# Two cross-attention and feed-forward layers on one core: keys and first queries of the second attention moved into the expert loop, GpSimd's preparations cut into small pieces

## The chip, the cores and the metric

The kernel runs on one core of a Trainium2 chip. The metric is the device time of one execution in microseconds (us); three runs of the kernel before took 1207.14, 1207.85 and 1209.04 us, so the median is 1207.85 us. Lower is better.

The core has a matrix engine (TensorE, PE in the rows; its weight loads are PEld), VectorE (DVE), ScalarE (ACT), GpSimd (POOL) and a queue for transfers (SyncE, SP). Each engine works through its own list of instructions in order, and waits between engines are semaphores. The matrix engine reads its operands from the on-chip memory SBUF and writes into PSUM, 8 banks of 512 float32 columns per partition.

## The reference

The input `x` is 32 x 64 = 2048 tokens of 128 features, and the context is 2048 rows of 96 features. Four residual blocks follow one another, each on a layer-normed `x`:

```python
x = x + L0_xattn(layernorm(x), ctx)   # 8 heads of 128; softmax(q k^T * 1.5 * 128**-0.5) v, one batch of 2048 tokens
x = x + L0_ffn(layernorm(x))          # 16 experts of width 64, 4 chosen by 2 of 4 groups, plus a shared expert of 128
x = x + L1_xattn(layernorm(x), ctx)   # 32 batches of 64 tokens, 16 heads of width 8, then relu MLP 128-256-128
x = x + L1_ffn(layernorm(x))          # ternary weights, x / (rms + eps), 128-512-128, exact gelu
```

In the second attention `q = x Wq + bq`, `k = y Wk + bk`, `v = y Wv + bv`, and each batch has its own 64 keys. The keys depend on the context alone, not on `x`.

## The kernel before

Tokens are worked in NC = 4 chunks of 512 (4 tiles of 128). Almost every product is done with three matmuls on rounded high and low parts (`mm3`): for that an operand is copied to a rounded "high" (mostly on ScalarE) and the difference is formed as "low" (VectorE or GpSimd). The order of the work on each engine is written out by hand in Python loops, and the counts on semaphores are constants.

**First attention.** 8 heads x 4 query chunks make 32 blocks. In a block the matrix engine forms scores against 16 key tiles in 8 pairs, ScalarE writes two exponentials per pair (`exps`), and the low part of the probabilities is a subtraction `p_low`: GpSimd does it for pairs 0 and 1 (`POOL_LOW = 2`), VectorE for pairs 2 to 7 (L912). Beside them VectorE reduces the row maxima of the next block (`max_block`, L897), without which the matrix engine may not overwrite the bank (L1434). In the first head VectorE also layer-norms chunks 2 and 3 (`ln_stats`, `ln_scale` with L858, `ln_low`). In `pool_body` (L474) GpSimd has, behind its two subtractions of each block of heads 0 and 1, one lump of preparation: constants and the selection matrix `sel` (`later_constants`), the split of seven weight matrices into high and low parts (`split_weights`, L455 and L457), each loaded into one staging buffer by SyncE once the former has been split, and the ternary weights (`ternary_weights`).

**Expert loop.** `U = NC * FT` = 4 x 9 = 36 units; a unit u is one 128-wide slice of the hidden layer for one chunk. On the matrix engine (L1522) an iteration issues `hidden(u)` (6 matmuls), `coefs(u)` (1, none in every ninth unit) and `moe_y(u - 2)` (3). On ScalarE it is `silu(u)` and then `moe_high(u - 1)` (L692 to L709), on VectorE `moe_act(u)` (two products), and the low part of `act` is formed by GpSimd (L515; every ninth unit and the last two by VectorE). `moe_y` adds up in bank 6 for even chunks and 7 for odd ones. The other of these two banks serves what is put in between: the values of the second attention (`V_AT`, L1395), routing coefficients, and `turn_back`, which transposes a finished chunk back so that VectorE can add it to `x` (`add_back`, L1091).

**Second attention, before.** Behind the loop the matrix engine turns back the last chunk, makes all keys (L1556), transposes four normed chunks (`ln_turn(3, n)`) and projects the queries of chunk 0; ScalarE copies, and VectorE and GpSimd mask the keys into four copies per batch (L1136, L522). Then come NU = 16 units of two batches: `scores1(u)` on the matrix engine (L1580), `soft1(u)` on VectorE (maximum L1143, subtraction L1146), `exp1(u)` on ScalarE (L735), `sums1(u)` on VectorE one unit later, the normalization on GpSimd (L537), and three units later (`U1_LAG = 3`) on the matrix engine the transposes of the probabilities and their products with the values (`probs_turn`, `values1`, L1595), with a copy of the transposes by ScalarE in between (`turn_out`). In the order of ScalarE's list `turn_out(u - 3)` stands ahead of `exp1(u)`:

```python
for v in values_units(u):
    turn_out(v)
if u < NU and u != U1_LAG:
    exp1(u)
```

In iteration 3 `values_units` returns units 0 and 1 together, and queries 1 to 3 are projected there at once.

Of the kernel before, what the change touches and what calls it, by code (L numbers as in the profile page):

```python
# [13 lines left out]
def two_layer_xattn_ffn(nc: bass.Bass, t, out):  # L14
# [39 lines left out]
    with stack:  # L54
# [118 lines left out]
        sb("attention_operands", [P, 2 * W])  # L173
        sb("attention_operands_too", [P, 2 * W - 64])
# [4 lines left out]
        kT1 = sb("kT1", [P, B, HP, M])  # L179

        qT1 = sb("qT1", [P, B, 2, M])


        UW = 4 * GU * 2 * M
        p1_own = sb("p1", [P, 2 * UW])
        p1 = [a.rearrange("p (e b g k) -> p e b g k", e=2, b=2, g=GU) for a in (
# [35 lines left out]
        kT_done, kT_copied, k0_masked, k_masked, v_done, v_copied = sems("kv1", "k k_copied k0_masked k_masked v v_copied")  # L222
# [25 lines left out]
        C_REST = 6  # L248
# [19 lines left out]
        def q1_bank(n):  # L268


            return n if n == 0 else 4 + n
# [4 lines left out]
        LN2_LAST, COEF_MORE, GATES_LAST, COEF_LAST = 4, 7, 6, 19  # L276
        V_AT = (2, 3, 8, 9, 10, 15, 16, 17)
# [37 lines left out]
        def values_bank(r):  # L315

            return 7 if V_AT[r] < FT + 2 else 6

# [19 lines left out]
        def ln_bank(k, n):  # L338

            if k == 2:  # L340
                return MX_BANK if n == 2 else Q_BANK
            return Q_BANK if k == 1 and n >= 2 else LN_BANK[k] + n
# [33 lines left out]
        def _(pool):  # L376
# [47 lines left out]
            def later_constants():  # L424
# [9 lines left out]
                pool.affine_select(out=earlier[:], in_=earlier[:], compare_op=ALU.is_gt, fill=0.0, base=0,  # L434
                                   pattern=[[1, 4], [-1, 4]], channel_multiplier=0).then_inc(c_rest, 1)
                for k, base in ((0, 0), (1, -2 * E)):
                    link(pool.memset(sel_parts[:, k], 1.0))
                    v = sel_parts[:, k].rearrange("e t (h f) -> e t h f", h=2)
                    link(pool.affine_select(out=v, in_=v, compare_op=ALU.is_equal, fill=0.0, base=base,
                                            pattern=[[-2, FT - 1], [-1, 2], [0, P // 2]], channel_multiplier=1))  # L440
                pool.tensor_tensor(sel[:], sel_parts[:, 0], sel_parts[:, 1], ALU.add).then_inc(c_rest, 1)

# [8 lines left out]
            def split_weights(k):  # L451
                name, hi, lo = to_split[k]
                n = t[name].shape[1]
                pool.wait_ge(ld_stage, 16 * (k + 1))
                pool.tensor_copy(hi, stage[:, 0:n]).then_inc(w_split, 1)  # L455
                pool.wait_ge(w_split, 2 * k + 1)
                pool.tensor_tensor(lo, stage[:, 0:n], f32(hi), ALU.subtract).then_inc(w_split, 1)  # L457

            def ternary_weights(k):

                if k:
                    pool.wait_ge(tern_done, k)
                pool.wait_ge(thr_done, 1)
                link(pool.tensor_scalar(neg_part[:], wt_raw[:, k, :], nthr[:, k:k + 1], None, ALU.is_lt))
                link(pool.tensor_scalar(wt_raw[:, k, :], wt_raw[:, k, :], thr[:, k:k + 1], None, ALU.is_gt))
                pool.tensor_tensor(wt[:, k, :], wt_raw[:, k, :], neg_part[:], ALU.subtract).then_inc(tern_done, 1)

# [6 lines left out]
            def pool_body(h, weights=None, first=False, last=False):  # L474
                for qb in range(NC):
# [16 lines left out]
                    if weights:  # L492
                        weights[qb]()

            def split_some(ks):
                return lambda: [split_weights(k) for k in ks]

            def constants_and_first_weights():
                later_constants()
                split_weights(0)  # L500

            pool_body(0, weights=[constants_and_first_weights, split_some((1,)), split_some((2,)), split_some((3,))], first=True)
            pool_body(1, weights=[split_some((4, 5)), split_some((6,)), lambda: ternary_weights(0), lambda: ternary_weights(1)])
# [15 lines left out]
            def mask_keys(n, j):  # L519

                pool.wait_ge(kT_copied, n + 1)
                pool.tensor_scalar(batches(kT1, n)[:, :, j, :], act_f[:, n].rearrange("p (b m) -> p b m", m=M),  # L522
                                   mask_pair[:, j:j + 1], None, ALU.mult).then_inc(k_masked, 1)

# [5 lines left out]
            pool.wait_ge(masks_done, 1)  # L530
            for j in range(HP):
                mask_keys(1, j)
            for u in range(NU):
                if u < 2 * HP:
                    mask_keys(2 + u // HP, u % HP)
# [15 lines left out]
        def _(act):  # L551
# [129 lines left out]

            def moe_high(u):
# [9 lines left out]
            for u in range(U + 4):  # L692
# [8 lines left out]
                if u == COEF_LAST + 1:  # L701
                    coefs_out(3)
                if u == GATES_LAST + 2:
                    route_exp(2)
                    load_function(ACT.Silu)
                if 1 <= u <= U:
                    moe_high(u - 1)
                if u >= 3 and (u - 3) % FT == FT - 1:
                    moe_out((u - 3) // FT)  # L709

            load_function(ACT.Exp)
            def k1_out(n):

                act.wait_ge(kT_done, n + 1)
                copy(act_f[:, n], ps[:, n, :]).then_inc(kT_copied, 1)

            k1_out(0)
            k1_out(1)
            for n in range(NC):
                ln_high(3, n)  # L720
            def q1_out(n):
                act.wait_ge(q1_done, n + 1)
                for r in range(2):
                    last = nc.scalar.activation(batches(qT1, n)[:, :, r, :], by_batch(q1_bank(n)), ACT.Identity,
                                                scale=mask2[:, r:r + 1], bias=bq_odd[:, r:r + 1])
                last.then_inc(q1_copied, 1)

            q1_out(0)
            k1_out(2)
            k1_out(3)  # L730

# [95 lines left out]
        def _(dve):  # L827
# [303 lines left out]
            add_back(0, NC - 1, 6 + (NC - 1) % 2)  # L1131
            ln_scale(3, NC - 1)
            for n in range(NC):
                ln_low(3, n)
            for j in range(HP):
                nc.vector.tensor_scalar(batches(kT1, 0)[:, :, j, :], act_f[:, 0].rearrange("p (b m) -> p b m", m=M),  # L1136
                                        mask_pair[:, j:j + 1], None, ALU.mult).then_inc(k0_masked, 1)

# [99 lines left out]
        def _(pe):  # L1238
# [130 lines left out]
            def moe_y(u):  # L1369
# [6 lines left out]
                if u == 2 * FT:  # L1376
                    pe.wait_ge(cT_copied, NC)
                if f == 0 and n >= 2:
# [37 lines left out]
            def pe_body(h, last_head=False, first_head=False):  # L1416
                for qb in range(NC):
                    i = h * NC + qb
                    more = not (last_head and qb == NC - 1)
                    for s in range(PAIRS):  # L1420
# [30 lines left out]
                        if not more and s == PAIRS - 1:  # L1451
                            coefs_turn(0)
                            coefs_turn(1)
                            pe.wait_ge(w_split, 2 * len(to_split))
                            pe.wait_ge(pf_done, NI * PAIRS)
# [65 lines left out]

            for u in range(U + 2):  # L1522
# [15 lines left out]
                if u in V_AT:  # L1538
# [5 lines left out]
                    if u == V_AT[5]:  # L1544
                        pe.wait_ge(x_ready, 1)
# [210 lines left out]
```

## Time and profile before

| What | Value |
|---|---|
| median of three runs | 1207.85 us |
| profiled execution, device time | 1208.53 us |
| its span, first to last instruction | 1206.8 us |
| PE busy | 1131.4 us (94%) |
| DVE busy | 869.5 us (72%) |
| ACT busy | 684.4 us (57%) |
| POOL busy | 325.7 us (27%) |
| mean granted clock of PE | 0.979 of full speed |

The shares are averages over stages. The 40 slices of the page show the matrix engine nearly full from the second slice to the thirty-fifth and at 60 to 80% in the last five, where VectorE rises instead. So the place matters: the first blocks of the first attention (about 38 to 159 us), the expert loop (about 950 to 1055 us) and the second attention (about 1055 to 1150 us) are read one by one.

### The profile page before, as it was taken

The numbers are of one execution on the slowest core, as the hardware profiler recorded it, in microseconds if no ns is written. First come the engines' busy times: TensorE is split into PE (matmuls) and PEld (weight loads), VectorE is DVE, ScalarE is ACT, GpSimd is POOL, SyncE is SP. The second block draws the span as 40 slices with busy tenths as digits, with TensorE's granted clock in tenths as the row PEclk, the third lists the DMA queues.
The fourth block names the chain that finished last, engine by engine and source line by source line (L and its number), as shares of the span: only waits on it lengthen the run. The fifth ranks groups of instructions, "written<-read, shape, count | busy, mean of one in ns | idle before, by whom it ended". The sixth has DMA issues, their size and how long they took to land.

```text
span 1206.8 us, 16034 instructions
## 1 busy us (share of the span) xinstructions
PE 1131.4 (94%) x5356; PEld 842.3 (70%) x5356; DVE 869.5 (72%) x1546; ACT 684.4 (57%) x844; POOL 325.7 (27%) x226
## 2 busy tenths in 40 slices
PE   5899999999999999999999999999999989967767
PEld 3667777777777777777777777777777667644546
DVE  5777777666677777777766667777777766778878
ACT  3555565566656555565556655556556555455655
POOL 5532221332211111111111221112111234465531
PEclk9899999999999999999999999999999999979878
DMA  6000000000000000000000000000000000000001
GB/s 169 20 21 20 3 9 2 1 1 0 0 0 0 0 0 0 0 0 0 0 0 0 0 0 0 0 0 1 1 1 1 1 1 1 1 1 2 1 1 35
DMA packets 8974, 8.75 MB, mean 7 GB/s; under 512 B 3011, under 2 KB 7686, under 8 KB 8838
## 3 DMA queue, kind: packets, MB, share of 16 engines
q1 hardware_dynamic: 4758, 6.40, 1.7%
q10 hardware_dynamic: 4176, 1.84, 0.6%
q8 instruction: 23, 0.38, 0.1%
q14 instruction: 17, 0.14, 0.0%
HBM read 7.19 MB, written 1.05 MB: 7 GB/s over the span
## 4 chain that ended last, share of the span: by engine, by line
PE 81%; DVE 13%; ACT 2%; issue 2%; DMA 1%; POOL 0%; DVEq 0%; ACTq 0%
PE ps L1243 21%; PE ps L1245 21%; PE ps L1244 21%; PE ps L1271 10%; PE ps L1513 2%; DVE max_part L897 2%; DVE p_lo L912 2%; DVE x_centred L858 1%; DVE gmax L1143 1%; PE ps L1250 1%; DVE tile_stats L839 1%; DMA ctxT<-in_ctxT_dram 1%; DVE gsum L1150 1%; PE ps L1277 1%; ACT x_centred L553 1%
## 5 line engine op out<-in xcount | busy, mean ns | idle before, releaser
L592 ACT ACTIVATE p_hi<-ps 128x1024 fp32r<-128x1024 f32 x256 | 262.8, 1026 | 366.8 <-PE ps L1245 366.8
L897 DVE TENSOR_REDUCE max_part<-ps 128x1 f32<-128x512 f32 x512 | 337.0, 685 | 86.0 <-PE ps L1271 85.9
L471 POOL TENSOR_TENSOR p_lo<-p_full,p_hi 128x1024 fp32r<-128x1024 f32 x64 | 152.1, 2397 | 686.7 <-ACT p_full L598 686.7
L598 ACT ACTIVATE p_full<-ps 128x1024 f32<-128x1024 f32 x256 | 261.0, 1019 | 0.0
L912 DVE TENSOR_TENSOR p_lo<-p_full,p_hi 128x1024 fp32r<-128x1024 f32 x192 | 240.4, 1252 | 1.0
L1271 PE MATMUL ps<-ctxT_hi,q_hi 96*128 96x512 f32 x512 | 206.7, 413 | 9.7 <-DVE max_part L897 9.2
L1243 PE MATMUL ps<-q_hi,ctxT_hi 100*128 100x512 f32 x512 | 206.4, 403 | 0.9 <-DVE q_hi L907 0.9
L1243 PE MATMUL ps<-p_hi,ctx_hi 128*97 128x512 f32 x512 | 204.9, 400 | 0.6 <-DVE p_lo L912 0.6
L1245 PE MATMUL ps<-q_hi,ctxT_lo 100*128 100x512 f32 x512 | 202.7, 396 | 0.0
L1244 PE MATMUL ps<-q_lo,ctxT_hi 100*128 100x512 f32 x512 | 202.3, 395 | 0.0
L1245 PE MATMUL ps<-p_hi,ctx_lo 128*97 128x512 f32 x512 | 201.9, 394 | 0.0
L1244 PE MATMUL ps<-p_lo,ctx_hi 128*97 128x512 f32 x512 | 201.8, 394 | 0.0
L1271 PEld LDWEIGHTS ps<-ctxT_hi,q_hi 96*128 96x128 f32 x512 | 97.1, 190 | 55.4 <-DVE max_part L897 31.5
L918 DVE RECIPROCAL recip_den<-ps 128x4 f32<-128x4 f32 x32 | 5.9, 183 | 166.2 <-PE ps L1513 166.2
L1243 PEld LDWEIGHTS ps<-q_hi,ctxT_hi 100*128 100x128 f32 x512 | 97.4, 190 | 23.6 <-DVE q_hi L907 1.2
L1244 PEld LDWEIGHTS ps<-q_lo,ctxT_hi 100*128 100x128 f32 x512 | 97.8, 191 | 21.2
L1245 PEld LDWEIGHTS ps<-q_hi,ctxT_lo 100*128 100x128 f32 x512 | 96.5, 189 | 22.3
L1243 PEld LDWEIGHTS ps<-p_hi,ctx_hi 128*97 128x97 f32 x512 | 83.7, 163 | 39.6 <-DVE p_lo L912 9.0
L1245 PEld LDWEIGHTS ps<-p_hi,ctx_lo 128*97 128x97 f32 x512 | 83.2, 163 | 35.3
L1244 PEld LDWEIGHTS ps<-p_lo,ctx_hi 128*97 128x97 f32 x512 | 84.2, 164 | 30.9
L515 POOL TENSOR_TENSOR act_lo<-act_full,act_hi 128x512 fp32r<-128x512 f32 x31 | 40.0, 1291 | 79.7 <-ACT act_hi L553 79.7
L642 ACT ACTIVATE act_gate<-ps 128x512 f32<-128x512 f32 x36 | 21.5, 597 | 47.4 <-PE ps L1245 47.3
(247 smaller groups left out, 1271.7 us busy)
## 6 DMA issues: line engine op xcount, KB each, us to landing
weight_stage<-in_w_dram SPq DMA_DIRECT2D x3, 576.0 KB, 3.4
x_tok<-in_x_dram ACTq DMA_DIRECT2D x4, 256.0 KB, 6.1
out_dram<-x_tok SPq DMA_DIRECT2D x4, 256.0 KB, 2.3
ctx_k<-in_ctx_dram ACTq DMA_DIRECT2D x1, 768.0 KB, 15.0
ctxT<-in_ctxT_dram SPq DMA_DIRECT2D x1, 768.0 KB, 9.4
wq0T<-in_wq_dram SPq DMA_DIRECT2D x1, 512.0 KB, 3.8
wo<-in_wo_dram SPq DMA_DIRECT2D x1, 512.0 KB, 11.2
wk0T<-in_wk_dram SPq DMA_DIRECT2D x1, 384.0 KB, 5.1
```

Source lines behind the costliest of these rows:

```text
L471: pool.tensor_tensor(p_lo[:, j % 4, :], p_f[:, j % 2, :], f32(p_hi[:, j % 4, :]), ALU.subtract).then_inc(pl_pool_done, 1)
L515: pool.tensor_tensor(act_lo[:, u % 4, :], act_f[:, u % 4, :], f32(act_hi[:, u % 4, :]), ALU.subtract).then_inc(alo_pool_done, 1)
L592: nc.scalar.activation(p_hi[:, j % 4, :], src, ACT.Exp, scale=SCORE0).then_inc(ph_done, 1)
L598: nc.scalar.activation(p_f[:, j % 2, :], src, ACT.Exp, scale=SCORE0).then_inc(pf_done, 1)
L642: nc.scalar.activation(act_g[:, u % 2, :], ps[:, u % 2, :], ACT.Silu).then_inc(gate_done, 1)
L897: nc.vector.reduce_max(mx_part[:, k // NC, k % NC:k % NC + 1], ps[:, max_bank(k, first), :], axis=AX).then_inc(mx_read, 1)
L912: nc.vector.tensor_tensor(p_lo[:, j % 4, :], p_f[:, j % 2, :], f32(p_hi[:, j % 4, :]), ALU.subtract).then_inc(pl_done, 1)
L1243: mm(o, l_hi, r_hi, start=start, stop=False)
L1244: mm(o, l_hi, r_lo, start=False, stop=False)
L1245: return mm(o, l_lo, r_hi, start=False, stop=stop)
L1271: mm(ps[:, max_bank(k, first), :], q_hi[0:C, i % 2, qt * P:(qt + 1) * P], ctxT_hi[0:C, kc * W:(kc + 1) * W], start=True, stop=True).then_i ...
L1513: last = mm(y_out[:, k, 0:D + 1], o_sb[:, k * P:(k + 1) * P], b_h, start=True, stop=True)
```

## The change

It makes the keys (four chunks) and the queries of chunks 0 and 1 inside the expert loop, with the layer norm's transposes of chunks 0 to 2, puts the masks of the keys on ScalarE (16 activations with a scale, in place of copies by ScalarE and products by VectorE and GpSimd), moves two groups of values (V_AT) and the last routing coefficients, and leaves chunk 3's add-back, norm and queries and chunk 2's queries to the first four iterations of the second attention. In that loop `exp1(u)` now stands ahead of `turn_out`, and units 0 and 1 are valued in iterations 3 and 4. GpSimd's preparations become a generator; in heads 0 and 1 GpSimd takes one piece each time VectorE has finished one of its six subtractions of a block. Weights of 1152 columns are split in halves of 576. The parts below stand in the order of the file: constants, GpSimd (`constants_and_weights`, `pool_body`), ScalarE (`k1_out`; its part of the expert loop, between `silu(u)` and `moe_high(u - 1)`; its part of the second attention), VectorE (second attention) and the matrix engine (expert loop).

```diff
-        C_REST = 6
+        C_REST = 5
...
-            return [0, 1] if u == U1_LAG else [u - U1_LAG] if u > U1_LAG + 1 else []
+            return [u - U1_LAG] if u >= U1_LAG else []
...
-            return n if n == 0 else 4 + n
+            return 7 if n == 0 else 6
...
-        LN2_LAST, COEF_MORE, GATES_LAST, COEF_LAST = 4, 7, 6, 19
-        V_AT = (2, 3, 8, 9, 10, 15, 16, 17)
+        LN2_LAST, COEF_MORE, GATES_LAST, COEF_LAST = 4, 7, 6, 14
+        V_AT = (2, 3, 8, 9, 10, 12, 15, 23)
+        K_AT = (16, 24, 32, 34)
+        LN3_TURN = (18, 27, 36)
+        Q1_AT = (21, 30)
+        K_BANK = (6, 7, 6, 6)
...
+            def constants_and_weights():
+                half = FT * P // 2
...
+                for k, (name, hi, lo) in enumerate(to_split):
+                    n = t[name].shape[1]
+                    parts = [slice(a, min(a + half, n)) for a in range(0, n, half)]
+                    pool.wait_ge(ld_stage, 16 * (k + 1))
+                    for part in parts:
+                        last = pool.tensor_copy(hi[:, part], stage[:, part])
+                        if part is parts[-1]:
+                            last.then_inc(w_split, 1)
+                        yield
...
+            pieces = constants_and_weights()
...
-                    if weights:
-                        weights[qb]()
+                    if beside:
+                        for j in range(POOL_LOW, PAIRS):
+                            pool.wait_ge(pl_done, (h * NC + qb) * (PAIRS - POOL_LOW) + j - POOL_LOW + 1)
+                            next(pieces, None)
...
+            pool_body(0, beside=True, first=True)
+            pool_body(1, beside=True)
...
+            def k1_out(n, part):
+                act.wait_ge(kT_done, n + 1)
...
+                for j in range(part * HP // 2, (part + 1) * HP // 2):
+                    nc.scalar.activation(batches(kT1, n)[:, :, j, :], by_batch(K_BANK[n]), ACT.Copy,
+                                         scale=mask_pair[:, j:j + 1]).then_inc(k_masked, 1)
...
+                for n in range(NC):
+                    if u in (K_AT[n] + 1, K_AT[n] + 2):
+                        k1_out(n, u - K_AT[n] - 1)
+                if u - 1 in LN3_TURN:
+                    ln_high(3, LN3_TURN.index(u - 1))
+                if u - 1 in Q1_AT:
+                    q1_out(Q1_AT.index(u - 1))
...
+                if u == U1_LAG - 1:
+                    q1_out(2)
                 if u == U1_LAG:
-                    for n in range(1, NC):
-                        q1_out(n)
+                    ln_high(3, 3)
+                if u < NU:
                     exp1(u)
+                if u == U1_LAG:
+                    q1_out(3)
                 for v in values_units(u):
                     turn_out(v)
-                if u < NU and u != U1_LAG:
-                    exp1(u)
...
+                if u == U1_LAG - 1:
+                    ln_scale(3, 3)
+                if u == U1_LAG:
+                    ln_low(3, 3)
                 if u < NU:
                     soft1(u)
+                if u == 0:
+                    add_back(0, NC - 1, 6 + (NC - 1) % 2)
...
+                if u in K_AT:
+                    n = K_AT.index(u)
+                    pe.wait_ge(*((v_copied, 7), (v_copied, 8), (x_ready, 3), (k_masked, 3 * HP))[n])
+                    mm(ps[:, K_BANK[n], :], wk1[:], chunk(ctxT[0:C + 1, :], n), start=True, stop=True).then_inc(kT_done, 1)
...
+                    if u == V_AT[7]:
+                        pe.wait_ge(x_ready, 2)
...
                 if u == COEF_LAST:
-                    pe.wait_ge(v_copied, 8)
+                    pe.wait_ge(x_ready, 1)
                     coefs_turn(3)
...
+                    pe.wait_ge(*((v_copied, 6), (q1_copied, 1), (q1_copied, 2))[(u - LN3_AT + 1) // FT])
                     turn_back(Y_copied, (u - LN3_AT + 1) // FT, 6 + (u - LN3_AT + 1) // FT % 2)
```

## Rows read from the trace of the kernel before

**Rows 1.** Busy time by stretch: us, five engines' busy us (count), granted clock, DMA.

```profile
52.00:53.00 1.00, 1.00 (x4) 0.70 (x3) 1.00 (x3) 0.00 (x0) 0.00 (x0) 0.50 0.96 387
...
67.64:99.36 31.72, 29.53 (x131) 21.18 (x130) 24.37 (x44) 17.09 (x20) 10.08 (x6) 1.00 0.06 20
...
129.53:159.15 29.62, 28.44 (x126) 20.92 (x126) 22.13 (x34) 16.50 (x19) 8.52 (x5) 1.00 0.01 3
...
159.15:187.22 28.07, 28.07 (x126) 21.11 (x126) 19.80 (x30) 16.48 (x19) 6.58 (x7) 1.00 0.03 10
```

**Rows 2.** Timeline, blocks 0, 1 and 4: start, us, engine, line, operation.

```profile
47.77 2.89 DVE L858 TENSOR_SCALAR x_centred<-x_tok,mean_var,row_scale 128x128 f32<-128x128 f32 x4
...
77.33 2.67 POOL L457 TENSOR_TENSOR expert_weights<-weight_stage,expert_weights 128x1152 fp32r<-128x1152 f32 x1
...
78.05 3.04 DVE L912 TENSOR_TENSOR p_lo<-p_full,p_hi 128x1024 fp32r<-128x1024 f32 x1
...
165.23 1.22 DVE L912 TENSOR_TENSOR p_lo<-p_full,p_hi 128x1024 fp32r<-128x1024 f32 x1
```

**Rows 3.** Timeline of PE, blocks 0 and 1: [idle before, and what ended it].

```profile
51.32 0.80 PE L1271 MATMUL ps<-ctxT_hi,q_hi 96*128 96x512 f32 x1 [2.47 <-DVE max_part L897]
...
81.74 0.50 PE L1271 MATMUL ps<-ctxT_hi,q_hi 96*128 96x512 f32 x1 [1.07 <-DVE max_part L897]
```

**Rows 4.** Timeline of the expert loop, units 30 to 33, all engines.

```profile
1038.10 0.60 ACT L642 ACTIVATE act_gate<-ps 128x512 f32<-128x512 f32 x1 [0.71 <-PE ps L1245]
...
1038.59 0.62 ACT L553 ACTIVATE act_hi<-act_full 128x512 fp32r<-128x512 f32 x1
...
1039.29 1.29 POOL L515 TENSOR_TENSOR act_lo<-act_full,act_hi 128x512 fp32r<-128x512 f32 x1 [1.01 <-ACT act_hi L553]
...
1041.12 0.40 PE L1243 MATMUL ps<-act_hi,expert_weights 128*128 128x512 f32 x1
...
1044.57 0.40 PE L1243 MATMUL ps<-xT_hi,expert_weights 128*128 128x512 f32 x1
...
1045.21 0.68 DVE L1091 TENSOR_TENSOR x_tok<-x_tok,ps 128x512 f32<-128x512 f32 x1
```

**Rows 5.** Timeline behind the expert loop: keys (PE) and queries (ACT).

```profile
1055.95 3.60 PE L1556 MATMUL ps<-ctxT,wk 97*128 97x512 f32 x8
...
1062.86 1.45 ACT L724 ACTIVATE qT<-ps,bq_by_parity,mask 128x512 f32<-128x512 f32 x2 [0.35 <-PE ps L1245]
```

**Rows 6.** Timeline from the loop's end to the fifth unit of the attention.

```profile
1053.80 0.50 PE L1243 MATMUL ps<-act_hi,expert_weights 128*128 128x512 f32 x1 [0.66 <-DVE act_lo L1085]
...
1056.15 0.69 DVE L1091 TENSOR_TENSOR x_tok<-x_tok,ps 128x512 f32<-128x512 f32 x1 [2.40 <-PE ps L1250]
...
1059.48 1.68 DVE L858 TENSOR_SCALAR x_centred<-x_tok,mean_var,row_scale 128x128 f32<-128x128 f32 x4 [1.12 <-POOL row_scale L447]
...
1068.55 1.23 DVE L1143 TENSOR_REDUCE gmax<-ps 128x16 f32<-128x1024 f32 x1 [2.18 <-PE ps L1580]
...
1088.92 1.23 DVE L1143 TENSOR_REDUCE gmax<-ps 128x16 f32<-128x1024 f32 x1 [6.58 <-PE ps L1580]
```

**Rows 7.** Timeline of the second attention, units 6 to 15.

```profile
1095.18 1.06 ACT L735 ACTIVATE ternary_raw<-ternary_raw 128x1024 f32<-128x1024 f32 x1 [1.36 <-DVE ternary_raw L1146]
...
1096.15 1.06 ACT L553 ACTIVATE x_centred<-ps 128x512 f32<-128x512 f32 x2
...
1097.62 1.14 PE L1580 MATMUL ps<-kT,qT 64*128 64x256 f32 x8
...
1098.04 1.22 DVE L1146 TENSOR_TENSOR p<-ps,gmax 128x1024 f32<-128x1024 f32 x1
...
1099.29 1.06 ACT L735 ACTIVATE p<-p 128x1024 f32<-128x1024 f32 x1 [2.08 <-DVE p L1146]
...
1126.20 1.90 PE L1580 MATMUL ps<-kT,qT 64*128 64x256 f32 x8
...
1132.21 1.23 DVE L1143 TENSOR_REDUCE gmax<-ps 128x16 f32<-128x1024 f32 x1
```

More of the change, by code:

```diff
@@ L315, in values_bank @@
         def values_bank(r):
-            return 7 if V_AT[r] < FT + 2 else 6
+            return 6 if r in (5, 6) else 7
         def coefs_bank(n):
@@ L341, in ln_bank @@
                 return MX_BANK if n == 2 else Q_BANK
+            if k == 3:
+                return 6 + n % 2
             return Q_BANK if k == 1 and n >= 2 else LN_BANK[k] + n
@@ L435, in later_constants @@
                                    pattern=[[1, 4], [-1, 4]], channel_multiplier=0).then_inc(c_rest, 1)
+                yield
+                for k, (name, hi, lo) in enumerate(to_split):
[6 more added lines that the diff above has]
+                            last.then_inc(w_split, 1)
+                        yield
+                    pool.wait_ge(w_split, 2 * k + 1)
+                    for part in parts:
+                        last = pool.tensor_tensor(lo[:, part], stage[:, part], f32(hi[:, part]), ALU.subtract)
+                        if part is parts[-1]:
+                            last.then_inc(w_split, 1)
+                        yield
+                for k in range(2):
+                    if k:
+                        pool.wait_ge(tern_done, k)
+                    pool.wait_ge(thr_done, 1)
+                    link(pool.tensor_scalar(neg_part[:], wt_raw[:, k, :], nthr[:, k:k + 1], None, ALU.is_lt))
+                    yield
+                    link(pool.tensor_scalar(wt_raw[:, k, :], wt_raw[:, k, :], thr[:, k:k + 1], None, ALU.is_gt))
+                    yield
+                    pool.tensor_tensor(wt[:, k, :], wt_raw[:, k, :], neg_part[:], ALU.subtract).then_inc(tern_done, 1)
+                    yield
                 for k, base in ((0, 0), (1, -2 * E)):
                     link(pool.memset(sel_parts[:, k], 1.0))
+                    yield
                     v = sel_parts[:, k].rearrange("e t (h f) -> e t h f", h=2)
@@ L472, in p_low, with pool_body @@
                                    ALU.subtract).then_inc(pl_pool_done, 1)
-            def pool_body(h, weights=None, first=False, last=False):
+            def pool_body(h, beside=False, first=False, last=False):
                 for qb in range(NC):
@@ L680, in _, with q1_out @@
             silu(1)
+            def k1_out(n, part):
+                act.wait_ge(kT_done, n + 1)
+                if n + part == 0:
+                    act.wait_ge(masks_done, 1)
+                for j in range(part * HP // 2, (part + 1) * HP // 2):
+                    nc.scalar.activation(batches(kT1, n)[:, :, j, :], by_batch(K_BANK[n]), ACT.Copy,
+                                         scale=mask_pair[:, j:j + 1]).then_inc(k_masked, 1)
+            def q1_out(n):
+                act.wait_ge(q1_done, n + 1)
+                for r in range(2):
+                    last = nc.scalar.activation(batches(qT1, n)[:, :, r, :], by_batch(q1_bank(n)), ACT.Identity,
+                                                scale=mask2[:, r:r + 1], bias=bq_odd[:, r:r + 1])
+                last.then_inc(q1_copied, 1)
             def moe_high(u):
@@ L707, in _ @@
                     moe_high(u - 1)
+                if u == U + 1:
+                    load_function(ACT.Exp)
                 if u >= 3 and (u - 3) % FT == FT - 1:
                     moe_out((u - 3) // FT)
[L711 to L730, printed above, removed]
             def exp1(u):
@@ L1130, in _ @@
                     ln_scale(3, n)
[L1131 to L1137, printed above, removed]
+                if u - 1 in LN3_TURN[0:2]:
+                    ln_low(3, LN3_TURN.index(u - 1))
+            ln_low(3, 2)
             def soft1(u):
@@ L1519, in _, with project1 @@
             pe_body(H0 - 1, last_head=True)
+            def project1(n):
+                pe.wait_ge(ln_lo, 2 * NC + n + 1)
+                mm3(ps[:, q1_bank(n), :], wq1_hi[:], wq1_lo[:], chunk(xT_hi, n), chunk(xT_lo, n)).then_inc(q1_done, 1)
             for u in range(U + 2):
@@ L1550, in _ @@
+                if u in LN3_TURN:
+                    n = LN3_TURN.index(u)
+                    pe.wait_ge(k_masked, (1, 2, 4)[n] * HP)
+                    ln_turn(3, n)
+                if u in Q1_AT:
+                    n = Q1_AT.index(u)
+                    pe.wait_ge(Y_copied, n + 2)
+                    project1(n)
                 if u >= LN3_AT - 1 and (u - LN3_AT + 1) % FT == 0 and u < U:
+                    pe.wait_ge(*((v_copied, 6), (q1_copied, 1), (q1_copied, 2))[(u - LN3_AT + 1) // FT])
@@ L1551, in _ @@
                     turn_back(Y_copied, (u - LN3_AT + 1) // FT, 6 + (u - LN3_AT + 1) // FT % 2)
-            turn_back(Y_copied, NC - 1, 6 + (NC - 1) % 2)
-            for n in range(NC):
-                mm(ps[:, n, :], wk1[:], chunk(ctxT[0:C + 1, :], n), start=True, stop=True).then_inc(kT_done, 1)
-            for n in range(NC):
-                ln_turn(3, n)
-            def project1(n):
-                pe.wait_ge(ln_lo, 2 * NC + n + 1 if n == 0 else 3 * NC)
-                mm3(ps[:, q1_bank(n), :], wq1_hi[:], wq1_lo[:], chunk(xT_hi, n), chunk(xT_lo, n)).then_inc(q1_done, 1)
@@ L1626, in _ @@
                     scores1(u)
+                if u == 1:
+                    turn_back(Y_copied, NC - 1, 6 + (NC - 1) % 2)
+                    project1(2)
+                if u == U1_LAG - 1:
+                    pe.wait_ge(x_ready, NC)
+                    ln_turn(3, 3)
                 if u == U1_LAG:
-                    for n in range(1, NC):
-                        project1(n)
+                    pe.wait_ge(q1_copied, 3)
+                    project1(3)
                     pe.wait_ge(q1_copied, NC)
```

72 lines of the change are left out of this document (24 added, 48 removed).

## The prediction

> **What bounds the kernel now.** I read the page's busy shares and slices first: TensorE is full for most of the span, but not in the first blocks and not in the last five slices. Then each of these stretches by its own views: busy time by stretch, the timeline of one engine, and what ended each idle time.
>
> In the first attention a block without extra work takes 28.07 us, all of it TensorE; blocks 1 and 3 take 31.72 and 29.62 [rows 1]. What is late there is VectorE: TensorE waits for a row maximum 2.47 us in block 0, 1.07 in block 1 and about as long in blocks 2 and 3 [rows 3]. VectorE is late because GpSimd holds it up: a subtraction of 1.22 us alone [rows 2] takes 3.04 when it starts at 78.05 while GpSimd's split runs from 77.33 to 80.00; it ends 1.1 us after GpSimd does. In block 0 the norm of a chunk takes 2.89 instead of about 1.1 for the same cause [rows 2].
>
> The expert loop is bound by TensorE with little slack: GpSimd's low part is ready at 1039.29 + 1.29 = 1040.58 and TensorE comes to it at 1041.12 [rows 4], 0.54 us later. Ahead of it stand ScalarE's silu (from 1038.10) and the high part (from 1038.59), back to back.
>
> Behind the loop there is a gap from the last expert product (1053.80 and two more matmuls, so 1054.5) to the first maximum at 1068.55 [rows 6], and a second one of 6.58 us ahead of unit 4 at 1088.92. From there VectorE sets the pace: 11 units to 1132.21 [rows 7] are 43.3 us, 3.94 each. TensorE waits in this stretch without harm.
>
> **Part one, GpSimd in pieces.** Each piece starts when VectorE has just ended a subtraction, and VectorE then mostly reduces maxima, the work that is not held up in these rows. The pieces are at most about half of the 2.67 us split, 1.34 us. In an undisturbed block eight pairs share 28.07 us, 3.5 each, and a subtraction lasts 1.22 [rows 1, 2], so some 2.3 us lie between two of them. So the collisions go. Block 0: the 2.47 us wait shrinks to about 0.4, another 0.3 goes, and the 3.3 us that TensorE then spent at half the granted clock (0.50, the level of 1.2 GHz [rows 1]) give back about 1.6: 4.0 us. Block 1: the subtraction is 1.82 us shorter, all in front of two waits of TensorE: 1.8. Blocks 2 and 3: one wait of 1.1 to 1.3 each: 2.7. Sum -8.5 us. Blocks 1 to 3 are longer by 7.8 us in all if block 2 stands midway between its neighbours (31.72, 29.62 against 28.07 [rows 1]), with block 0's 4.0 at most -11.8; the other bound is -3: a piece that must wait for its weights' load starts whenever that lands, and four of them (one in each of the blocks 0 to 3) could each hold a subtraction for 1.34 us. I stay near the first, as the loads have a whole gap between two subtractions.
> The row shows that the subtraction ends 1.1 us after GpSimd's instruction ends, so it waited for the rest of it [rows 2]. The Trainium skill (SBUF — State Buffer, "Who interferes with whom") says the same in stronger words: the port pair is locked for a whole instruction, whoever starts first, and the other side is fully blocked. By that rule smaller pieces do not remove the conflict but cap it, and the load-bound pieces would give back up to 5.4 us, so -3 in place of -8.5.
>
> **Part two, the expert loop grows.** On TensorE four key products at 3.60 / 4 = 0.9 us [rows 5], two queries at three matmuls and three groups of four transposes are added. From 1041.12 to 1044.57 stand 13 matmuls and one such group [rows 4], which fits 0.235 and 0.4 us; that makes 0.7 for a query, and 3.6 + 1.4 + 1.2 = 6.2 us in all, none of it hidden, since TensorE is the bound. It also meets new waits.
> - The coefficients at u = 14, values at u = 23 and keys at u = 32 wait for `add_back` of the same unit. In unit 32 now that addition runs from 1045.21 to 1045.89, while TensorE is through with the unit at 1044.57 [rows 4]: 1.4 us, three times 4.2.
> - The turn-backs of chunks 1 and 2 wait for ScalarE's two query activations, 1.45 us [rows 5] put behind silu: 0.65 us twice, 1.3.
> - The key masks, 16 activations in pairs priced as the query's two (1.4), stand between silu and the high part. The slack is 0.54, so the first pair of a chunk makes TensorE late by 0.9 to 1.2, the second by 0.2 to 0.5. Queued behind it are the high part, GpSimd's low part and `moe_y`. At the end of the loop (u = 34 to 36) nothing else is left to fill: 1.6 us. In all 5.5.
> Sum 17.2, less some 2 us of waits that the loop has today in the same units: +15 us. Bounds: 4 (the products alone, all waits covered) and 20 (every wait as above, and one spell at the low clock). What hides nothing here is TensorE itself; what was hidden before was the gap behind the loop.
>
> **Part three, the entry.** The last expert product then ends at 1054.5 + 15 = 1069.5, and the scores of unit 0 follow at once: first maximum at 1070.7 where it was 1068.55. +2.2 us. Bounds: -8.8 and +7.2, from those of the loop.
>
> **Part four, the first four units.** VectorE now also has chunk 3's add-back and statistics (1056.15 to 1058.36, 2.2 us), its norm (1.68 beside GpSimd [rows 6]) and low part (0.7 like the addition, behind a high part that ScalarE makes only after `exp1(2)`, so 1 us with the wait). From unit 0 to unit 3: 3 x 3.94, less one sum (3.94 less maximum and subtraction, 2.46: 1.5), and these 4.9: 15.2. From unit 3 to 4 TensorE still waits for all queries, and ScalarE's last ones stand behind `exp1(3)`: a round as below, plus 1.45 and transposes that can't be made ahead, about 9.5. Together 24.7, where it is 20.4 now [rows 6]: +4.3. Bounds: 0 and +7.
>
> **Part five, a new loop between the engines.** This decides the time. On ScalarE `exp1(u)` now stands ahead of `turn_out(u - 3)`, and it waits for unit u's subtraction. On TensorE `values1(u - 3)` stands behind those copies, and `scores1(u + 1)` behind `values1(u - 3)`. So scores u -> maximum -> subtraction -> exponential u -> copies -> values -> scores u + 1 is a closed round, once per unit. Before, the copies stood ahead of the exponential, so one round carried the work on by two units. The round from rows: scores end to maximum 0.1, maximum 1.23 and subtraction to the exponential's start 1.25 (1098.04 to 1099.29), from there to the next scores' start 2.44 (1095.18 over the copies at 1096.15 to 1097.62), scores 1.14 [rows 7]: 6.2 us, above VectorE's 3.94. TensorE idles 3 us in each round. A wait of 2.47 us was followed by the low clock [rows 1, 3]; then scores take 1.90 in place of 1.14 [rows 7] and the round is 7.1 with slower values. Whether every such wait lowers it, these rows don't show; I take 6.8, nearer to the low clock: 11 x (6.8 - 3.94) = +31.5 us, bounds +25 and +36. GpSimd's normalization is no part of it: it has a whole round.
>
> **Part six, the end.** The values of unit 12 come behind the last exponential instead of ahead of it, so the MLP starts later against unit 15's maximum by a copy, its values and the transposes of the next: +3 (bounds 0 and +5). The rest stays.
>
> Sum: -8.5 + 2.2 + 4.3 + 31.5 + 3 = +32.5 against the profiled execution of 1208.5 us, so 1241.0; that one stands 0.7 us above the median, which makes 1240.3, say 1240 us.
>
> **Rivals.**
> 1. VectorE stays the bound of the second attention, the forecast's opposite side. For it: ScalarE waits 1.36 and 2.08 us ahead of its exponentials today [rows 7] and that costs nothing. Its place is ScalarE's order; it decides if a round of scores to scores is below 3.94 us. Against it: the sum of the rows is 6.2, and no step of it can start early. Then parts one to four remain: -8.5 + 2.2 + 4.3 = -2.0, 1206 us; and with the expert loop at its lower bound (+4 in place of +15) -13, 1195 us. Chance 0.10: 0.07 faster, 0.03 same.
> 2. The low clock all through the round (7.1 to 7.3), the expert loop at +20, GpSimd's pieces at -3. -3 + 7.2 + 6 + 37 + 4 = +51, 1259 us. For it: 3 us of idle TensorE in every round. Against it: all three would have to meet. Chance 0.10 for above 1255.
> 3. The pieces don't do what they say: they wait for loads and push GpSimd's own subtractions, so the first blocks stay as they are. 1249 us. The rows speak against it, as GpSimd is idle for more than half of these blocks (10.08 busy of 31.72 [rows 1]). Chance 0.05.
> The forecast, a round of 6 to 7.2 us with the gain in the first blocks: 0.75, in 1228 to 1254 us.
>
> **How the numbers follow.** Rivals 2 and 3 are slower too, so slower is 0.90, faster 0.07, and same (within 0.2%, about what a measurement of this kernel can tell) 0.03. The range of 1220 to 1257 leaves out rival 1 and most of rival 2, and below 1228 it takes in an expert loop that grows by 5 or less.
>
> **What would show each step.** Blocks 1 and 3 of the first attention at about 29.9 and 28.3 us, with subtractions of 1.22 only and half splits of 1.34 us on GpSimd. In the expert loop idle time of TensorE at u = 14, 23 and 32 ended by VectorE's addition, and `moe_y` waiting for low parts behind the key masks. The first maximum of the second attention some 6 us ahead of 1068.55. From unit 4 on maxima 6 to 7 us apart, VectorE idle for 2 us or more ahead of each, ended by scores, and TensorE's products with values waiting for ScalarE's copies behind an exponential. The forecast is wrong if the maxima stay 4 us apart, and its size is off if TensorE's loop grows by much less than 15 us.

## The result, and the profile after

The changed kernel takes 1243.44 us (median of 4 runs, 1242.53 to 1244.62) against 1208.24 us of the kernel before (1207.14 to 1209.04): 1.0293 times, with a 95% interval of 1.0275 to 1.031. The profiled span is 1240.8 us against 1206.8, so +34.0 us, and it divides into stretches as follows. (Where one stretch ends and the next begins is read from the same instruction in both traces.)

| stretch | before, us | after, us | difference | predicted |
|---|---|---|---|---|
| start to the first maximum of the second attention | 1068.55 | 1061.34 | -7.2 | -6.3 |
| its units 0 to 4 | 20.37 | 25.90 | +5.5 | +4.3 |
| its units 4 to 15 | 43.29 | 77.12 | +33.8 | +31.5 |
| unit 15's maximum to the end of the span | 74.6 | 76.4 | +1.9 | +3 |

The first blocks, in busy time by stretch of the kernel after (us, busy us of five engines with counts, granted clock, DMA share, GB/s). The two stretches are blocks 1 and 2, each from one group of B_h products to the next:

```profile
63.17:93.04 29.87, 29.22 (x130) 21.19 (x128) 22.93 (x44) 17.10 (x20) 12.82 (x10) 1.00 0.10 32
93.04:121.91 28.87, 28.68 (x127) 21.11 (x126) 20.94 (x33) 16.50 (x19) 10.12 (x11) 1.00 0.05 17
```

Block 1 was 31.72 [rows 1]; block 3 is now 28.2 where it was 29.62, and block 4 keeps its 28.1. About half of the gain lies ahead of them, in block 0: the group of B_h products that ends it starts at 63.17 where it started at 67.48, 4.3 us earlier. Its norm takes 1.11 us where it took 2.89 [rows 2], and TensorE then waits 0.21 us for the row maximum where it waited 2.47 [rows 3]:

```profile
46.77 1.11 DVE L865 TENSOR_SCALAR x_centred<-x_tok,mean_var,row_scale 128x128 f32<-128x128 f32 x4
...
48.53 0.51 PE L1279 MATMUL ps<-ctxT_hi,q_hi 96*128 96x512 f32 x1 [0.21 <-DVE max_part L904]
```

The timeline of block 1 shows why it is shorter:

```profile
70.72 1.22 DVE L919 TENSOR_TENSOR p_lo<-p_full,p_hi 128x1024 fp32r<-128x1024 f32 x1
...
72.01 1.42 POOL L459 TENSOR_TENSOR expert_weights<-weight_stage,expert_weights 128x576 fp32r<-128x576 f32 x1 [0.71 <-DVE p_lo L919]
...
79.95 0.67 POOL L453 CAST expert_weights<-weight_stage 128x576 fp32r<-128x576 f32 x1 [3.49 <-DMA weight_stage<-in_w_dram]
...
85.37 1.22 DVE L919 TENSOR_TENSOR p_lo<-p_full,p_hi 128x1024 fp32r<-128x1024 f32 x1
...
86.67 1.43 POOL L459 TENSOR_TENSOR expert_weights<-weight_stage,expert_weights 128x576 fp32r<-128x576 f32 x1 [3.08 <-DVE p_lo L919]
...
87.56 1.62 DVE L919 TENSOR_TENSOR p_lo<-p_full,p_hi 128x1024 fp32r<-128x1024 f32 x1
```

At 72.01 GpSimd's half split starts just behind VectorE's subtraction and is over at 73.43, before the next one. The split of 2.67 us and the subtraction of 3.04 [rows 2] are gone; of 192 subtractions the longest is the 1.62 at 87.56.

The end of the expert loop in the kernel after (PE's bracket: idle time and what ended it):

```profile
991.01 0.66 PE L1425 MATMUL ps<-ident,spare 128*128 128x128 f32 x4 [1.75 <-DVE x_tok L1098]
...
1046.41 1.12 PE L1574 MATMUL ps<-ctxT,wk 97*128 97x512 f32 x2 [1.23 <-DVE x_tok L1098]
...
1051.97 0.50 PE L1251 MATMUL ps<-act_hi,expert_weights 128*128 128x512 f32 x1 [0.50 <-POOL act_lo L527]
...
1056.69 1.27 ACT L689 ACTIVATE kT<-ps,mask_pair 128x512 f32<-128x512 f32 x2
1056.84 0.69 DVE L1092 TENSOR_TENSOR act_lo<-act_full,act_hi 128x512 fp32r<-128x512 f32 x1 [0.88 <-ACT act_hi L554]
...
1057.59 0.50 PE L1251 MATMUL ps<-act_hi,expert_weights 128*128 128x512 f32 x1 [1.71 <-DVE act_lo L1092]
```

TensorE now waits for the additions at the coefficients and at the keys (and once, 1.23 us, at the values), and `moe_y` waits for low parts that stand behind the key masks. The last product with expert weights ends at 1060.2 instead of 1054.8, and the first maximum follows 1.1 us later, where 14 us used to lie.

Then the second attention. Busy time by stretch of the kernel after: the expert loop's last 119 us, units 0 to 4, units 4 to 15:

```profile
940.70:1060.00 119.30, 104.38 (x531) 76.72 (x529) 74.81 (x195) 64.55 (x120) 43.94 (x35) 0.99 0.00 1
1061.00:1087.00 26.00, 13.32 (x74) 8.14 (x70) 18.93 (x29) 9.55 (x14) 6.71 (x4) 0.63 0.00 0
1087.20:1164.40 77.20, 50.09 (x353) 31.11 (x354) 43.70 (x50) 26.22 (x41) 23.38 (x13) 0.65 0.00 1
```

and the same view of the kernel before for units 4 to 15:

```profile
1088.90:1132.20 43.30, 31.82 (x329) 20.14 (x326) 42.44 (x49) 24.90 (x39) 26.42 (x15) 0.96 0.01 2
```

VectorE was busy for 42.4 of 43.3 us; now it is busy for 43.7 of 77.2. It has the same work and no longer sets the pace. TensorE's work takes 50.1 us in place of 31.8, at a granted clock of 0.65 in place of 0.96. No single engine fills the stretch, so what fills it must be a round of waits, and the timeline shows it. Two rounds of the kernel after, of units 6 and 8 (the row at 1113.29 is of unit 7's round):

```profile
1101.87 1.23 DVE L1145 TENSOR_REDUCE gmax<-ps 128x16 f32<-128x1024 f32 x1 [3.11 <-PE ps L1598]
1103.13 1.22 DVE L1148 TENSOR_TENSOR p<-ps,gmax 128x1024 f32<-128x1024 f32 x1
...
1104.38 1.06 ACT L740 ACTIVATE p<-p 128x1024 f32<-128x1024 f32 x1 [5.28 <-DVE p L1148]
1105.35 1.07 ACT L554 ACTIVATE x_centred<-ps 128x512 f32<-128x512 f32 x2
...
1105.98 1.15 PE L1613 MATMUL ps<-x_centred,V 128*32 128x128 f32 x16 [3.14 <-ACT x_centred L554]
...
1107.05 2.08 PE L1598 MATMUL ps<-kT,qT 64*128 64x256 f32 x8
...
1109.18 1.23 DVE L1145 TENSOR_REDUCE gmax<-ps 128x16 f32<-128x1024 f32 x1 [3.41 <-PE ps L1598]
...
1113.29 1.14 PE L1613 MATMUL ps<-x_centred,V 128*32 128x128 f32 x16 [2.26 <-ACT x_centred L554]
...
1120.60 0.91 PE L1613 MATMUL ps<-x_centred,V 128*32 128x128 f32 x16 [2.26 <-ACT x_centred L554]
...
1121.44 1.42 PE L1598 MATMUL ps<-kT,qT 64*128 64x256 f32 x8
...
1122.90 1.23 DVE L1145 TENSOR_REDUCE gmax<-ps 128x16 f32<-128x1024 f32 x1 [2.51 <-PE ps L1598]
```

Read the start times downwards: the maximum is followed by the subtraction after 1.26 us, that by the exponential after 1.25, that by the copies of unit 3 after 0.97, those by its values after 0.63, those by the scores of unit 7 after 1.07, and those by the next maximum after 2.13. The sum is 7.31 us: each step starts on the one before it (the values on the first of the two copies). Unit 8's round, whose maximum stands at 1116.49, takes 6.41: there the values run at a granted clock of 1.00 and the scores at a mean of 0.76 (0.91 and 1.42 us), where unit 6's run at 0.50 (1.15 and 2.08 us). Seven of the eleven rounds take 7.3 us and four 6.4 to 6.6. The table of waits between 1055 and 1185 (us in total, times, longest us) says the same for the whole stretch:

```profile
DVE gmax L1145 <- PE ps L1598: 39.8, 13, 6.4
PE ps L1613 <- ACT x_centred L554: 31.9, 14, 3.1
```

VectorE waits for scores, TensorE for copies; and the copies stand behind an exponential that waits for VectorE.

### The profile page after: what moved, and what is told of

Same layout as the page of the kernel before. It is cut to its first block and busy times, and to the rows that moved or that the text cites. A ratio compares the mean times of both kernels' runs of the same rounds, so it can differ in the third digit from the quotient of the medians.

```text
span 1240.8 us, 16079 instructions
## 1 busy us (share of the span) xinstructions
PE 1145.7 (92%) x5356; PEld 847.1 (68%) x5356; DVE 858.0 (69%) x1542; ACT 691.7 (56%) x856; POOL 306.4 (25%) x221
## 5 line engine op out<-in xcount | busy, mean ns | idle before, releaser
L919 DVE TENSOR_TENSOR p_lo<-p_full,p_hi 128x1024 fp32r<-128x1024 f32 x192 | 234.2, 1220 | 1.0
```

The costliest lines, as they stand in the source:

```text
L919: nc.vector.tensor_tensor(p_lo[:, j % 4, :], p_f[:, j % 2, :], f32(p_hi[:, j % 4, :]), ALU.subtract).then_inc(pl_done, 1)
```

## The experiments

The first four ran on one chip beside the kernel before (1208.26 us), the last three on one chip beside it again (1208.31 us).

### The round opened on ScalarE

In the kernel after, `turn_out` goes ahead of `exp1` again, except in unit 3 where the last queries need the new order. All else stays.

```diff
-                if u < NU:
-                    exp1(u)
                 if u == U1_LAG:
+                    exp1(u)
                     q1_out(3)
                 for v in values_units(u):
                     turn_out(v)
+                if u < NU and u != U1_LAG:
+                    exp1(u)
```

> The changed kernel with one thing undone: ScalarE's copies of unit u-3 stand ahead of the exponential of unit u again (from unit 4 on). Theory (a closed round through five steps, once per unit): the maxima from unit 4 on are 3.9 to 4.0 us apart again instead of 7.0, 11 rounds give back 33.8 us and the end 1.9, so about 1208 us. Rival (TensorE at the low clock makes the second attention slow, whatever the order): within 5 us of 1243.

Measured: 1206.57 us (median of 10), 0.9989 times the kernel before (0.9975 to 1.0003). The order of two neighbours in one engine's list is worth 36.9 us. Busy time by stretch of this kernel, units 0 to 4 and 4 to 15, and two lines of its timeline:

```profile
1063.60:1089.50 25.90, 13.22 (x71) 7.94 (x70) 18.93 (x29) 9.24 (x13) 6.71 (x4) 0.62 0.00 0
1089.50:1133.00 43.50, 35.79 (x354) 22.69 (x355) 42.46 (x50) 26.32 (x41) 20.26 (x11) 0.91 0.01 1
```

```profile
1096.94 1.09 ACT L554 ACTIVATE x_centred<-ps 128x512 f32<-128x512 f32 x2
...
1098.43 0.73 PEld L1599 LDWEIGHTS ps<-kT,qT 64*128 64x128 f32 x8 [0.20 <-issue]
1098.44 1.13 PE L1599 MATMUL ps<-kT,qT 64*128 64x256 f32 x8
1098.66 1.23 DVE L1149 TENSOR_TENSOR p<-ps,gmax 128x1024 f32<-128x1024 f32 x1
...
1099.92 1.06 ACT L740 ACTIVATE p<-p 128x1024 f32<-128x1024 f32 x1 [1.89 <-DVE p L1149]
```

The copies at 1096.94 no longer wait for the subtraction, which starts only at 1098.66; the scores of the next unit are under way by then, and ScalarE's wait of 1.89 us costs nothing. Eleven units take 43.5 us again, with VectorE busy for 42.5 of them. Units 0 to 4 remain at 25.9: that part of the loss is not the round's.

### The round closed in the kernel before

```diff
+                if u < NU:
                     exp1(u)
                 for v in values_units(u):
                     turn_out(v)
-                if u < NU and u != U1_LAG:
-                    exp1(u)
```

> The kernel before with one thing of the change: the exponential of unit u ahead of the copies of unit u-3. Theory: from unit 5 on the maxima are 6.4 to 7.3 us apart, ten rounds at +3.1 us and some 2 us at the end: about 1240 us. Rival (the new entry or the work in the expert loop makes the attention slow): about 1208 us, as before.

Measured: 1241.37 us (1240.64 to 1242.62), 1.0276 times (1.0259 to 1.0293). The swap alone, with no new work in the expert loop and none moved on GpSimd, makes the kernel before 33.1 us slower. Ten of its units and its waits of TensorE between 1055 and 1185:

```profile
1093.00:1164.40 71.40, 44.36 (x313) 27.26 (x314) 39.99 (x47) 24.08 (x39) 29.51 (x17) 0.66 0.00 1
```

```profile
PE ps L1594 <- ACT x_centred L553: 33.6, 13, 6.0
```

7.1 us a unit at a granted clock of 0.66, with the wait of the kernel after. So, with TensorE's list as it is, the order is necessary for the loss (the experiment before) and sufficient for nearly all of it.

### GpSimd's pieces alone

The kernel before with `pool_body` and the piecewise preparation of the kernel after; nothing else. Its core:

```diff
-                    if weights:
-                        weights[qb]()
...
+                    if beside:
+                        for j in range(POOL_LOW, PAIRS):
+                            pool.wait_ge(pl_done, (h * NC + qb) * (PAIRS - POOL_LOW) + j - POOL_LOW + 1)
+                            next(pieces, None)
```

> The kernel before with GpSimd's preparations in small pieces and nothing else of the change. Theory: the first blocks give back 8.8 us by themselves, as in the trace of the changed kernel: 1199.4 us. Rival (the pieces give nothing without the rest): 1208 us.

Measured: 1199.87 us (1197.23 to 1201.2), 0.9935 times (0.9912 to 0.9957): 8.4 us faster. This part of the change does what the prediction gave it, and is hidden in the total by the rest. Taken from the first experiment, it also prices the keys and queries with the round open: 1206.57 - 1199.87 = 6.7 us of loss, where parts two to four (15 us in the loop, an entry without its gap, and the first units) came to 2.2 + 4.3 = 6.5; the runs of these kernels spread by more than the difference.

### The round opened on TensorE

ScalarE's order stays as in the kernel after, and TensorE issues the scores of unit u + 1 ahead of the values of unit u - 3, so that they no longer stand behind the copies.

```diff
-                if u < NU:
-                    scores1(u)
+                if u == 0:
+                    scores1(0)
...
+                if u + 1 < NU:
+                    scores1(u + 1)
```

> The changed kernel, exponential still ahead of the copies, but on TensorE the scores of unit u+1 are made ahead of the values of unit u-3, so the round is cut in another place. Theory: maxima 4 us apart again, and the wait ahead of unit 4 shrinks by some 3 us: about 1205 us. Rival (the exponential ahead of the copies costs ScalarE time by itself, or the clock is the cause): above 1235 us.

Measured: 1205.84 us (median of 10), 0.9983 times (0.9973 to 0.9993). The round can be cut at another place with the exponential still first, so it is the closed round that costs, not the exponential's place by itself. Its timeline around unit 5, the only slow one left behind unit 3:

```profile
1083.73 2.08 PE L1598 MATMUL ps<-kT,qT 64*128 64x256 f32 x8
...
1085.86 1.23 DVE L1145 TENSOR_REDUCE gmax<-ps 128x16 f32<-128x1024 f32 x1 [2.68 <-PE ps L1598]
...
1089.98 1.22 DVE L1145 TENSOR_REDUCE gmax<-ps 128x16 f32<-128x1024 f32 x1
```

The wait ahead of unit 4 (6.43 us in the kernel after) has become one of 2.68 ahead of unit 5; from there the maxima are 3.8 to 4.1 us apart.

### The additions ahead of the expert activations

On the first experiment's kernel: VectorE issues `add_back` of chunks 0 to 2 ahead of its part of the same unit's activations, so that TensorE finds `x_ready` earlier at u = 14, 23 and 32.

```diff
             for u in range(U + 1):
+                n, step = divmod(u - LN3_AT, FT)
+                if 0 <= n < NC - 1 and step == 0:
+                    add_back(0, n, 6 + n % 2, stats=False)
                 if u < U:
...
-                n, step = divmod(u - LN3_AT, FT)
-                if 0 <= n < NC - 1 and step == 0:
-                    add_back(0, n, 6 + n % 2, stats=False)
```

> The first experiment's kernel (copies first again), with VectorE's add-back of chunks 0 to 2 put ahead of the products of the same unit (u = 14, 23, 32) instead of behind them. Theory (these three waits of TensorE, 1.75 + 1.23 + 1.23 us in the trace of the changed kernel, lengthen the expert loop one for one): 4.2 us off the first experiment's 1206.6, so 1202.4. Rival (they cover the key masks and query copies that come right behind, and those become the wait): 0 to 1.5 us.

Measured: 1201.61 us (1200.91 to 1203.25), 0.995 times (0.9933 to 0.9966), 5.0 us below the first experiment's kernel. TensorE's line at the coefficients shows what is left of the 1.75 us:

```profile
988.09 0.66 PE L1426 MATMUL ps<-ident,spare 128*128 128x128 f32 x4 [0.43 <-DVE x_tok L1099]
```

The two waits of 1.23 us are gone from its trace, so 3.8 of the 4.2 us went, which refutes the rival. The rest of the 5.0 is within the spread of these runs (the first experiment's lie between 1204.0 and 1211.2). These waits were real losses, and only a matter of VectorE's order.

### Pieces, and the queries spread over three units

From the third experiment's kernel: the keys stay behind the expert loop, and the projections of chunks 1 to 3 with their ScalarE work go into units 1 to 3, one each, instead of all into unit 3. The exponential of unit 3 also moves: it now stands behind the copies of units 0 and 1.

```diff
-                if u == U1_LAG:
-                    for n in range(1, NC):
-                        q1_out(n)
-                    exp1(u)
+                if 1 <= u < NC:
+                    q1_out(u)
                 for v in values_units(u):
                     turn_out(v)
-                if u < NU and u != U1_LAG:
+                if u < NU:
                     exp1(u)
...
+                if 1 <= u < NC:
+                    project1(u)
                 if u == U1_LAG:
-                    for n in range(1, NC):
-                        project1(n)
```

> The third experiment's kernel (pieces only), keys and norm behind the loop as before, with queries 1, 2 and 3 projected and copied one each in iterations 1, 2 and 3 of the second attention, ahead of that unit's exponential, instead of all in iteration 3, and the copies of units 0 and 1 ahead of exponential 3. Theory (the wait of 6.6 us ahead of unit 4 comes from ScalarE's six query activations, not from the place of the keys): it shrinks by 4 to 5 us, 1199.9 becomes about 1195.5. Rival (the wait is TensorE's transposes and values of units 0 and 1): under 1.5 us.

Measured: 1196.26 us (1195.21 to 1199.13), 0.9904 times (0.9886 to 0.9922). It is the lowest median of the study, 12 us below the kernel before. The maximum of unit 4, in the timeline of the pieces alone and in that of this kernel:

```profile
1078.69 1.23 DVE L1154 TENSOR_REDUCE gmax<-ps 128x16 f32<-128x1024 f32 x1 [6.69 <-PE ps L1592]
```

```profile
1077.36 1.23 DVE L1152 TENSOR_REDUCE gmax<-ps 128x16 f32<-128x1024 f32 x1 [3.97 <-PE ps L1590]
```

The wait ahead of unit 4 is 2.7 us shorter, less than the 4 to 5 of the theory and more than the rival's 1.5; the medians lie 3.6 apart. Each side has a part of it: ScalarE's query activations in front of it took 4.11 us for six and take 1.43 for two, 2.7 less. The 3.97 us that remain lie behind the transposes and values of units 0 and 1, which occupy TensorE from 1070.71 to 1076.2.

### Everything of the change, mended

The change with the copies first, the additions early and the scores ahead together.

```diff
                 for v in values_units(u):
                     turn_out(v)
+                if u < NU and u != U1_LAG:
+                    exp1(u)
...
+                    add_back(0, n, 6 + n % 2, stats=False)
                 if u < U:
...
+                if u + 1 < NU:
+                    scores1(u + 1)
```

> The changed kernel with the three mends together: copies first from unit 4 on, add-backs ahead of the products, scores one unit ahead. Theory: 1206.6 less 4.2 and less the 3.7 us that the wait ahead of unit 4 loses with the scores ahead: about 1199, so keys and queries in the expert loop give nothing over the pieces alone (1199.9). Rival (the mends free the gain that was meant): 1195 or less.

Measured: 1197.68 us (1196.97 to 1200.21), 0.9912 times (0.9895 to 0.9928). With its three orders mended, the whole change is faster than the kernel before by 10.6 us, yet 8.4 of that are the pieces. That leaves some 2 us for the keys and queries inside the expert loop, which is not clear of the spread: these runs lie between 1196.97 and 1200.21, those of the pieces alone between 1197.23 and 1201.2. The theory's 1199 is nearer than the rival's 1195 or less. This kernel and that of the experiment before can't be told apart either (their intervals overlap). Moving the keys took away most of the 14 us behind the loop, but all of that work was put where TensorE had no room.

## Why the prediction was right, and where it missed

**Part one, pieces (-8.5).** The loop's unit 12 starts 8.8 us earlier (980.49 against 989.29), and the pieces alone are worth 8.4. Block 0, the largest term, was priced at 4.0 and gave 4.3, in the steps that were forecast: norm and wait shrink as shown above, and the granted clock between 52 and 53 is 1.00 instead of 0.50. Block 1 was to be about 29.9 us and is 29.87; block 3 was to be 28.3 and is 28.2. The pieces hardly collide, but the one collision is not of the kind that was feared. The piece that waits for a load, at 79.95, collides with nothing. The one at 86.67 was released by VectorE's subtraction (85.37 to 86.59) like the others; the next subtraction began only 0.97 us behind that one's end, where the prediction counted on some 2.3. The collision costs 0.40 us (1.62 in place of 1.22). This subtraction ends at 89.18, 1.08 us after GpSimd's piece, as the long one did before [rows 2]. That pair agrees to within 0.14 us with the stronger rule of the Trainium skill (SBUF — State Buffer, "SBUF: two separate sides") that the side that comes second is blocked until the other's whole instruction is done: the subtraction would then have ended 1.22 us after GpSimd. The -3 us drawn from it would have needed four collisions of 1.34 us.

**Part two, expert loop (+15).** It grew by 14.3 us from unit 12 to the last `moe_y`. The three waits for the additions were priced at 4.2 and measured 1.75 + 1.23 + 1.23 = 4.2; that they are equal is luck, as the rows behind the price give 1.32 each (1045.89 - 1044.57) and not 1.4. Three terms were mis-sized. The waits for the query copies were priced at 0.65 each and took 0.42. The waits behind the key masks were priced at 5.5 and took 0.74 + 0.73 + 0.50 + 1.71 = 3.7. And the products cost more than their 6.2: TensorE's waits in this stretch are 8.9 us in all where they were 2.3, so 6.6 of the 14.3 are waits (priced at 11 less 2) and the other 7.7 are work. I did not settle which product is the dearer one. The sum came near 15 because these misses cancel in part.

**Part three, entry (+2.2 before the pieces).** First maximum 7.2 us earlier, predicted 6.3: the difference of 0.9 comes from the two parts above.

**Part four, units 0 to 4 (24.7, measured 25.9).** Here two terms were too small. Chunk 3's norm beside GpSimd was priced at 1.68 from the row of before [rows 6] and took 2.66, since it ran into the whole normalization of unit 1 (of its four instructions one took 1.97 us and ended 0.08 us behind GpSimd; the others took 0.25 to 0.34):

```profile
1069.66 2.66 DVE L865 TENSOR_SCALAR x_centred<-x_tok,mean_var,row_scale 128x128 f32<-128x128 f32 x4
...
1069.82 1.90 POOL L538 TENSOR_TENSOR p<-p,ginv 128x1024 f32<-128x1024 f32 x1 [2.79 <-DVE ginv L1155]
...
1080.39 1.43 ACT L695 ACTIVATE qT<-ps,bq_by_parity,mask 128x512 f32<-128x512 f32 x2
...
1081.88 1.97 PE L1258 MATMUL ps<-ident,p 128*128 128x128 f32 x8 [3.11 <-ACT qT L695]
...
1085.12 2.08 PE L1598 MATMUL ps<-kT,qT 64*128 64x256 f32 x8
...
1087.24 1.23 DVE L1145 TENSOR_REDUCE gmax<-ps 128x16 f32<-128x1024 f32 x1 [6.43 <-PE ps L1598]
```

These are lines of the kernel after between units 1 and 4. The step from unit 3 to unit 4 was put at 9.5 and took 10.3: TensorE waits 3.11 us for the last queries, and its transposes, values and scores then run at a granted clock of 0.50. The 9.5, a round of 6.8 and 1.45 for the queries, left 1.25 for the transposes, which took 1.97.

**Part five, the closed round (6.8 a unit, measured 7.01).** The mechanism is shown by three runs: cut on ScalarE or on TensorE, it goes; closed in the kernel before, it comes with 33.1 us. The size missed by 0.2 a unit, 2.3 us in sum. The prediction's full-clock bound of 6.2 is close to unit 8's 6.41, though that one was at the full clock only in part. Its 7.1 at the low clock was too low: it took scores of 1.90 from a row of before [rows 7], and here they take 2.08, with values that take 0.23 longer. Seven rounds of 7.3 and four of 6.4 to 6.6 give the mean.

**Part six, end (+3, measured +1.9).** The values of unit 12 do stand behind the last exponential (1166.87, their copies 1167.84). The copies that follow for unit 13 start 5.65 us behind the last maximum (1170.01 against 1164.36), where it was 3.48 (1135.69 against 1132.21, kernel before): 2.2 us, of which 1.9 reach the end. The step was over-priced by 1.1.

**The rivals.** That VectorE stays the bound fell with the 3 us of idle time ahead of each maximum; its price for the rest, 1206 us, is what the opened round measured (1206.57). That the pieces fail fell with the third experiment. Of the worst case only the round near 7.1 came true, not the loop at +20 nor the pieces at -3. The misses have both signs (-0.9 and -1.1 against +1.2 and +2.3), so the sum of 32.5 came out near the span's 34.0 and the medians' 35.2 partly because they cancel.

## What to carry to other kernels

Before two instructions of an in-order engine change places, write down for each engine what stands behind what, and follow the arrows round: if they close within one unit, the sum of the round's latencies is the new time per unit, however idle every engine is. An instruction that waits for nothing new belongs ahead of one that waits for the current unit's work. A change of several parts is to be run part by part: here -8.4 us from one part and +36.9 from the order of two calls lay hidden in one number.

## What the runs showed that I had not expected

A closed round costs more than its latencies at full clock. The idle time that it puts on TensorE, 2.3 to 3.1 us a round, comes with a mean granted clock of 0.65 instead of 0.96, and the values and scores inside the round, which are on its path, then take 1.15 and 2.08 us instead of 0.91 and 1.13. That is not steady, and I did not settle what decides it: behind an idle time of 2.26 us the same values took 1.14 us at 1113.29 and 0.91 at 1120.60. With the round open on ScalarE, TensorE still has a wait of 1.28 us ahead of the values at 1101.88, but these take 0.91 and the scores behind them 1.14.
